# The second attention in products of 64 rows with queries masked block by block, and a bias term formed as a row

## What was changed

The masks for queries become four columns instead of two, one for each pair of heads that shares 64 rows. Projected queries are stored unmasked, and VectorE makes a masked copy of 512 queries for each block ahead of it (`queries1`). Scores then use 64 rows for each head, values are split into two products of 64 rows that swap halves of the array, and the fill products likewise go in pairs of 64 rows, two outputs at a time; the value projections of two 512-column tiles are now made together in every odd block. In each step the first value halves now go ahead of the scores of two steps later, and the second halves behind them. New semaphores order the halves. The first two score products no longer wait for the last evictions of the projections. The bias term becomes one row: products of 64 rows with the bias column as weights and 512 columns of `Wo` moving, in block 27; SyncE takes the row through DRAM into a column layout, and VectorE adds `bo` in block 30.

```diff
@@ -206,7 +207,9 @@
     VW = NTT * 1040
     V1 = at("V1", VW, BF16, R_Y)
     K1 = at("K1", 2 * T, BF16, R_TU)
-    Q1 = [at(f"Q1{i}", 4 * 512, BF16, R_TU + 8192 + 4096 * i) for i in range(NT)]
+    Q1 = [at(f"Q1{i}", 2 * 512, BF16, R_TU + (8192, 10240, 12288, 20480)[i]) for i in range(NT)]
+    QT = [at(f"QT{i}", 512, BF16, R_TU + (14336 + 1024 * i if i < 4 else 22528 + 1024 * (i - 4)))
+          for i in range(6)]
     Y1 = [at(f"Y1{i}", 8 * 512, BF16, (R_XL, R_XL + 8192, R_WP, R_WP + 8192)[i]) for i in range(NT)]
...
@@ -637,8 +644,8 @@
             row += [("V", 4 * pr + j) for j in range(4)]
         if b in (7, 23):
             row = [("T", b // 16)] + row
-        if b == 28:
-            row = [("B", 0)]
+        if b == 27:
+            row += [("B", 0), ("B", 1)]
         FILL.append(row)
     FBASE = [sum(len(r) for r in FILL[:b]) for b in range(NB + 1)]
@@ -663,10 +670,10 @@
             plan = {2: 2, 6: 2, 9: 2, 12: 2}
         elif "V" in kinds:
             plan = {2: 2 if "T" in kinds else 1, 3: 2, 4: 3, 5: 3, 6: 4, 7: 4, 10: 4, 11: 4, 12: 4, 13: 4}
-        elif "GB" in kinds:
+        elif "B" in kinds:
+            plan = {2: 1, **{kt: 2 for kt in range(4, 12)}}
+        else:
             plan = {2: len(kinds)}
-        else:
-            plan = {kt: 6 for kt in range(2, 13)} if kinds else {}
         PLAN.append(plan)
     def pieces_before(b):
...
@@ -837,6 +845,10 @@
                 if kind == "V":
                     return e.matmul(px, x0s(c, a * 128, 128)[r:r + 64, :],
                                     WV[1][r:r + 64, c * 512:(c + 1) * 512], start=first, stop=last)
+                if kind == "B":
+                    return e.matmul(px[0:1, :], BV[r:r + 64, c:c + 1],
+                                    WO0[r:r + 64, c * 1024 + a * 512:c * 1024 + a * 512 + 512],
+                                    start=first, stop=last)
                 if kind in ("NK", "NQ"):
                     return e.matmul(px, BLK[r:r + 64, :],
                                     (KS if kind == "NK" else QS)[r:r + 64, a * 512:(a + 1) * 512],
...
@@ -895,17 +910,6 @@
                         e.wait_ge(t_tot, a + 1)
                         e.matmul(px[:, 0:1], ONES_F[:, :], RS1[:, :],
                                  start=True, stop=True).then_inc(af_mm, 1)
-                    else:
-                        e.wait_ge(d_wo0, 16 * NFC)
-                        e.wait_ge(d_bv, 16)
-                        for fc in range(NFC):
-                            for c in range(NFC):
-                                m = e.matmul(px[:, fc:fc + 1],
-                                             WO0[:, c * 1024 + fc * 128: c * 1024 + fc * 128 + 128],
-                                             BV[:, c:c + 1], start=(c == 0), stop=(c == NFC - 1))
-                                if fc + c < 2 * NFC - 2:
-                                    yield
-                        m.then_inc(af_mm, 1)
                     yield
             scores(0)
@@ -1031,8 +1035,7 @@
                     e.tensor_scalar_mul(THRV[:, 1:2], THRV[:, 0:1], -1.0)
                     e.drain()
                 else:
-                    e.tensor_add(BO2[:, :], px[:, 0:8], BO[:, :]).then_inc(f_ev, 1)
-                    e.drain()
+                    e.tensor_copy(BROW[0:1, a * 512:(a + 1) * 512], px[0:1, :]).then_inc(f_ev, 1)
             for b in range(NB):
                 if b > 0:
@@ -1041,6 +1044,10 @@
                     normalize(b - 3)
                 if b > 1:
                     reciprocals(b - 2)
+                if b == 30:
+                    e.wait_ge(d_bo, 32)
+                    e.tensor_add(BO2[:, :], BO2[:, :], BO[:, :])
+                    e.drain()
                 if b < 28 and b % NT in (1, 2):
                     nx = b // NT + 1
...
@@ -1147,6 +1154,14 @@
                             ).then_inc(d_rb[b % 2], 16)
             for b in range(NB):
+                if b == 28:
+                    e.wait_ge(f_ev, FBASE[28])
+                    e.dma_start(dram["den"][NB - 1:NB, :], BROW[0:1, :]).then_inc(d_bo, 16)
+                    e.wait_ge(d_bo, 16)
+                    e.dma_start(BO2[:, :], dram["den"][NB - 1].rearrange("(f p) -> p f", p=128),
+                                allow_slow_non_contiguous=True).then_inc(d_bo, 16)
+                    e.wait_ge(d_bo, 32)
                 e.wait_ge(po_ev, b + 1)
                 e.dma_start(dram["den"][b:b + 1, 0:512], TU[b % 3][64:65, 0:512]).then_inc(d_dn, 16)
                 e.dma_start(dram["den"][b:b + 1, 512:1024], TU[b % 3][0:1, 512:1024]).then_inc(d_dn, 16)
...
@@ -1336,12 +1348,23 @@
                 if g in (2, 4, 14, 16):
                     next(norm)
+        BLOCK = [(i % 2, i // 2) for i in range(16)] + [(2, p) for p in range(8)] + [(3, p) for p in range(8)]
+        def qt(b):
+            return QT[b % 4 if b < 16 else 4 + b % 2]
+        def queries1(e, b):
+            qc, p = BLOCK[b]
+            q0 = (p // 4) * 512
+            e.tensor_scalar_mul(qt(b)[:, :], Q1[qc][:, q0:q0 + 512], QM[:, p % 4:p % 4 + 1]).then_inc(u_q, 1)
         def qkv1_dve(e):
             e.memset(V1.rearrange("p (n f) -> p n f", f=130)[:, :, 64:66], 1.0)
             e.wait_ge(c_msk, 1)
-            e.reduce_sum(QM[:, :], HMASK.rearrange("p (r s) -> p s r", s=2), axis=AX.X)
+            e.reduce_sum(QM, HMASK.rearrange("p (a v) -> p v a", v=4), axis=AX.X)
             e.drain()
-            e.tensor_scalar_mul(QM[:, :], QM[:, :], 0.25)
+            e.tensor_scalar_mul(QM, QM, 0.25)
             e.drain()
             norm = norm_dve(e, 7)
             xsv = XS.rearrange("p (c q t) -> p c q t", q=4, t=4)
...
@@ -1350,10 +1373,8 @@
                 px = S[:, (g % 4) * 512:(g % 4) * 512 + 512]
                 e.wait_ge(j_mm, g + 1)
                 if j < 4:
-                    for s in range(2):
-                        q0 = (2 * s + j // 2) * 512
-                        i = e.tensor_scalar_mul(Q1[tc][:, q0:q0 + 512], px, QM[:, s:s + 1])
-                    i.then_inc(j_dve, 1)
+                    q0 = (j // 2) * 512
+                    e.tensor_copy(Q1[tc][:, q0:q0 + 512], px).then_inc(j_dve, 1)
                 else:
                     e.tensor_copy(v1_tile(tc, j), v1_psum(px)).then_inc(j_dve, 1)
                 if g in (5, 7, 15, 17, 19, 21, 23):
@@ -1363,6 +1384,10 @@
                     e.reduce_sum(xsv[:, 4 * h:4 * h + 4, i, :],
                                  XL[i][:, 2048 * h:2048 * h + 2048].rearrange(
                                      "p (c t k) -> p c t k", c=4, t=4), axis=AX.X)
+                if g == 23:
+                    e.drain()
+                    for b in range(3):
+                        queries1(e, b)
                 elif g == 31:
...
@@ -1403,14 +1427,19 @@
         NPIECES = {22: (8, 8), 23: (8,), 24: (8,), 26: (9, 9), 27: (8, 8, 9, 9), 28: (8, 8),
                    29: (9, 9), 30: (9, 9)}
-        def pieces_by(b, k):
+        def inserted(b):
             n = FIRST[b + 1] - FIRST[b]
-            total = 8 if b < 16 else 16 if b in SUMS or b in OGRP else 0
-            if n == 4:
-                return (0, 0, 4, 8)[k]
-            at = k - k % 2 if n > 8 else k
-            return min(total, -(-total * max(0, at - 1) // max(1, n - 3)))
+            if b == 0:
+                return {3: 1}
+            if b < 16:
+                return {2: 3, 3: 3, 4: 4, 5: 3, 6: 3} if b % 2 else {}
+            if b not in SUMS and b not in OGRP:
+                return {}
+            if n == 12:
+                return {k: 2 for k in range(2, 10)}
+            return {k: 2 if k % 3 == 1 else 1 for k in range(2, 14)}
         def v1_weights(tt, p, aa):
...
@@ -1428,46 +1457,116 @@
             m.then_inc(u_mm, 1)
             yield
+        def values_pair(e, pool, n):
+            tc, x0 = 2 + n // 4, (n % 4) * 128
+            for turn in range(2):
+                if turn == 1:
+                    e.wait_ge(u_turn, n + 1)
+                for c in range(NFC):
+                    for o in range(2):
+                        r = 64 * ((turn + o) % 2)
+                        m = e.matmul(pool[:, o * 512:(o + 1) * 512],
+                                     XL[tc][r:r + 64, c * 512 + x0:c * 512 + x0 + 128],
+                                     WV1[o][r:r + 64, c * 512:(c + 1) * 512],
+                                     start=(c == 0 and turn == 0), stop=(c == NFC - 1 and turn == 1))
+                    if c == NFC - 1 and turn == 0:
+                        m.then_inc(u_turn, 1)
+                    if c < NFC - 1 or turn == 0:
+                        yield
+            m.then_inc(jf_mm, 2)
+            yield
...
+        def pairs_ahead(b):
+            return sum(1 for a in range(b) if (a < 16 and a % 2) or a in SUMS or a in OGRP)
         def att1_pe(e):
             def scores(i):
                 b, kt = STEP[i]
                 qc, p = BLOCK[b]
-                t, s = p // 4, p % 2
+                t = p // 4
```

(170 more changed lines are left out.)

## The computation

```python
# layer 0: softmax attention, 16 heads of 64, then a feed-forward part with ternary weights
x = x + softmax(q @ k.T / 8) @ v @ Wo.T + bo          # q, k, v from layernorm(x) @ Wqkv.T + bqkv
x = x + gelu(layernorm(x) @ tern(W1).T + b1) @ tern(W2).T + b2
# layer 1: linear attention, 16 heads, query and key of 16 features, values of 64
qf, kf = taylor_exp(q), taylor_exp(k)                 # [1, x/2, vec(x x^T)/(4 sqrt(2))], so that
A = tril(qf @ kf.T)                                   #   qf.kf = 1 + s + s*s/2 with s = q.k/4
x = x + (A @ v) / (qf . cumsum(kf)) @ Wo1
x = x + (silu(layernorm(x) @ wg.T) * (layernorm(x) @ wu.T)) @ wd.T   # int8-like weights / 127
```

## Where the time went without the edit

| what | value |
|---|---|
| time, median of 3 runs | 2205.0 us (2204.48 to 2209.01) |
| span of the profiled execution, slowest core | 2206.1 us |
| spans of the 8 cores | 2180.0 to 2206.1 us |
| TensorE busy | 2068.5 us, 94% |
| ScalarE busy | 1103.5 us, 50% |
| VectorE busy | 884.3 us, 40% |
| second attention | 1314 to 1674.6 us |
| one of its 16-step blocks (1582.0 to 1602.6 us) | 20.6 us, granted TensorE clock 0.83 |

### Profiler output for the unedited kernel

One profiled execution on the slowest core, in us unless ns is written; L12 is line 12 of the kernel. 1 busy time (PEld: TensorE's weight loads), 2 busy tenths in 40 slices (PEclk: granted clock), 3 DMA queues, 4 the chain that ended last, 5 costly groups with the idle time before them and its releaser, 6 DMA issues.

```text
span 2206.1 us, 33332 instructions; the slowest of 8 cores (2180.0 to 2206.1 us)
## 1 busy us (share of the span) xinstructions
PE 2068.5 (94%) x11464; PEld 894.2 (41%) x11464; DVE 884.3 (40%) x1194; ACT 1103.5 (50%) x1213; POOL 183.7 (8%) x296
## 2 busy tenths in 40 slices
PE   3999899889989999999999999999999999999999
PEld 1444444444433344444444443323223444444444
DVE  4555767666655640111111266634444331111111
ACT  1398898899889241222313127888893321001100
POOL 1111112221212000000000000000000000110001
PEclk8999999999989999999999999999999999999999
DMA  8346546674656655656574401212011944954437
GB/s 100 66 133 178 139 133 169 183 188 142 195 180 206 163 127 145 148 147 140 153 153 96 77 1 31 66 39 40 16 35 35 121 64 71 144 76 76 71 53 110
DMA packets 311726, 243.11 MB, mean 110 GB/s; under 512 B 207760, under 2 KB 273296, under 8 KB 311440
## 3 DMA queue, kind: packets, MB, share of 16 engines
q0 software_dynamic: 112448, 147.87, 32.2%
q1 hardware_dynamic: 199120, 93.12, 17.3%
HBM read 270.83 MB, written 25.69 MB: 134 GB/s over the span
## 4 chain that ended last, share of the span: by engine, by line
PE 77%; ACT 8%; DMA 3%; DVE 3%; issue 3%; DVEq 1%; ACTq 0%; SPq 0%; POOL 0%; POOLq 0%
PE S L1687 15%; PE G L1218 10%; PE S L1206 10%; PE G L1713 7%; PE G L820 6%; PE G L1467 6%; ACT P L945 6%; PE G L845 4%; PE S L1442 4%; PE S L796 3%; PE G L1423 2%; ACT PA L1536 2%; PE S L1174 2%; PE G L1489 1%; PE S L1311 1%
## 5 line engine op out<-in xcount | busy, mean ns | idle before, releaser
L945 ACT ACTIVATE P<-S,NEGC 128x1024 bf16<-128x1024 f32 x512 | 543.6, 1112 | 67.6 <-PE S L796 59.7
L820 PE MATMUL G<-P,V 64*128 64x512 bf16 x2040 | 392.8, 385 | 49.2 <-ACT P L945 40.4
L1536 ACT ACTIVATE PA<-S,CB 128x1024 bf16<-128x1024 f32 (+1 forms) x320 | 297.8, 987 | 56.4 <-PE S L1442 53.5
L1725 ACT ACTIVATE MASK<-S 128x512 bf16<-128x512 f32 x96 | 57.4, 598 | 365.1 <-PE S L1687 365.0
L1230 ACT ACTIVATE HID<-S,B 128x512 bf16<-128x512 f32 x128 | 86.9, 686 | 281.9 <-PE S L1206 281.6
L820 PEld LDWEIGHTS G<-P,V 64*128 64x128 bf16 x2040 | 124.6, 93 | 250.5 <-issue 222.8
L1218 PE MATMUL G<-HID,W2S 128*128 128x512 bf16 x1024 | 221.7, 379 | 4.5 <-ACT HID L1230 4.5
L1206 PE MATMUL S<-XL,W1S 128*128 128x512 bf16 x1024 | 222.5, 379 | 0.2 <-issue 0.2
L796 PE MATMUL S<-QP,KP 64*128 64x512 bf16 x1024 | 204.9, 383 | 1.1 <-PEq L537 1.1
L1687 PE MATMUL S<-XL,WGS 128*128 128x512 bf16 x768 | 182.8, 381 | 3.0 <-DMA WUS<-wu 2.8
L1467 PE MATMUL G<-PA,V 128*128 128x512 bf16 (+3 forms) x640 | 176.2, 358 | 6.8 <-DVE PA L1585 4.4
(11 more groups left out here) (183 smaller groups left out, 2023.8 us busy)
## 6 DMA issues: line engine op xcount, KB each, us to landing
WSL<-w POOLq DMA_DIRECT2D x128, 512.0 KB, 5.4
W1S<-w1b SPq DMA_DIRECT2D x32, 1024.0 KB, 5.4
W2S<-w2b SPq DMA_DIRECT2D x32, 1024.0 KB, 6.7
WGS<-wg POOLq DMA_DIRECT2D x12, 1024.0 KB, 9.0
WDS<-wd POOLq DMA_DIRECT2D x16, 768.0 KB, 8.6
WUS<-wu POOLq DMA_DIRECT2D x11, 1024.0 KB, 13.5
RB<-rden SPq DMA_DIRECT2D x64, 128.0 KB, 4.3
w1b<-WTB POOLq DMA_DIRECT2D x32, 256.0 KB, 3.6
```

The source lines that it names most:

```text
L820: m = e.matmul(G[b % 2][:, aa * 512:(aa + 1) * 512], V0[r:r + 64, v0:v0 + 128], P[i % 4][r:r + 64, aa * 512:(aa + 1) * 512], start=(kt == ...
L945: e.activation(P[i % 4][:, :], S[:, (i % 2) * 1024:(i % 2) * 1024 + 1024], AF.Exp, bias=NEGC[pr % 2][:, 0:1]).then_inc(s_exp, 1)
L1536: e.activation(P1[i % 4].rearrange("p (a f) -> p a f", a=2)[:, :, off:512], S[:, (i % 2) * 1024:(i % 2) * 1024 + 1024].rearrange("p (a f) ...
```

## Forecast, written ahead of the run

TensorE was taken to bound most second-attention steps, afterwards ScalarE, or VectorE in short blocks. Second attention and query eviction 43 us, bias row about 10: 2205 - 53 = 2152 us, 8 times in 10 between 2136 and 2176 us.

## Measured

The kernel now needs 1.2% less time.

The changed kernel takes 2183.1 us (median; 2180.2 in its fastest run), the one before 2207.0 us in the same comparison: a ratio of 0.9882, 95% interval 0.9859 to 0.9906. That is 24 us of the 53 us forecast, and 7 us above the range.

The account below looks back on a forecast made before the run.

Parts of the forecast that it names:

- The excess comes with going from 32 rows to 128 and back: Second attention, steps between plain projections: about 0.2 us of each 0.86 us stretch is lost to switching row counts.
- The bias term holds the first attention at 0.50; about 10 us go: First attention: bias term holds the granted clock at the 1.2 GHz level; forming it as a row saves about 10 us.
- should fit beside ScalarE: First attention: the bias term, as a row of 512 columns in the block before, was to fit beside ScalarE's work.
- The single query eviction gives about 3 us: Ahead of the second attention: evicting the queries once saves about 3 us.
- A 16-step block: 1.4 us each, and 4 us of clock: Second attention, eight 16-step blocks of 17.0 us, ScalarE busy 15.65: 11 us saved, some 4 us more from the clock.
- A 12-step block: 2 us each: Second attention, six 12-step blocks with projections, 13.6 us each, ScalarE busy 11.4: 12 us saved.
- A pair of short blocks falls from 13.2 to 11.6 us, 13 us for eight: Second attention, pairs of a 4-step and an 8-step block, VectorE busy 9.8 us: 1.6 us saved in each.
- The way to the other side, masked queries on VectorE's path: Second attention: each of 32 blocks waits 2 us for masked queries, 64 us back, 2216 us; slower given 0.04.

## Review

### Why the forecast had the direction and half the size

**The main cause of what was measured.** The kernel became 24 us faster (ratio 0.9882). The bias term formed as a row gives about 10 us of it: put alone into the kernel before, it gave 0.9953 (0.9935 to 0.9970), though by the median of the cores only 4 us were left of it where the second attention begins. The single query eviction gives 2 us. The second attention gives 11.6 us, from 360.3 to 348.7 us. Its twelve- and sixteen-step blocks with fill became 19 us shorter (83.0 to 76.9 us and 143.6 to 130.7 us), where the trace shows no more time lost between products of 32 and of 128 rows and the clock at 0.99 to 1.00 instead of 0.96 to 0.98. Its short blocks became 9 us longer (100.4 to 109.4 us), since the paired fill is copied out by VectorE ahead of masks that TensorE waits for: 10.1 us of such waits where there had been none, at a granted clock of 0.95 instead of 1.00.

**"The excess comes with going from 32 rows to 128 and back."** Right. A step with two fill products took 1.29 us and takes 1.08 us for the same columns, five pairs 0.215 us apart. The Trainium skill (TensorEngine Tiling (Array Packing), Key Properties) says that changing the tiling mode drains TensorE; the trace agrees, with 0.2 us for a step that went from 32 rows to 128 and back.

**"The bias term holds the first attention at 0.50; about 10 us go."** Right in size, and in the clock: in that stretch it is now 1.00, and ScalarE does 19 operations in 18 us where it did nine. That the row "should fit beside ScalarE" holds only in part: where it is formed, seven of ScalarE's operations took 10.3 us instead of the 7.2 us that they take at 1.02 us each, so some 3 us of the gain went there.

**"The single query eviction gives about 3 us."** About right: from the first projection of layer 1 to the first square it took 61.3 us and takes 59.3 us.

**"A 16-step block: 1.4 us each, and 4 us of clock."** Right: 12.9 us where 15 were forecast. **"A 12-step block: 2 us each."** Half: 6.1 us for six where 12 were forecast. With VectorE's order altered so that evictions go behind masks, the two gave 15.8 and 8.4 us.

**"A pair of short blocks falls from 13.2 to 11.6 us, 13 us for eight."** This is the step that failed: the pair went up to 14.0 to 14.5 us, 9 us more instead of 13 less, 22 of the missing 29 us. I had set the new bound by VectorE's busy time, 9.8 of 13.2 us, and asked how much work is added to it. VectorE's busy time hardly changed (69.3 to 71.6 us); what changed is when its work becomes ready and what stands ahead of what. The diff shows it: all fill of two blocks in steps 2 to 6 of one, a copy twice as wide, and that copy placed ahead of the last mask. VectorE idles 2.54 us for the fill, copies for 1.23 us, and TensorE waits 1.26 us for the mask behind. All such waits of the second attention went from 4.4 to 22.0 us.

Two runs show it. With only VectorE's order altered, evictions behind the masks, the waits fell to 9.1 us, the second attention to 337.6 us and the ratio to 0.9819 (0.9800 to 0.9838): 11 us of the stage were order alone, 6 us in the short blocks and 5 in the others. In the others the waits were gone. In the short blocks they fell only from 10.1 to 7.1 us, since the copy now stood ahead of the next block's masks; most of the 6 us there is the clock, back from 0.95 to 1.00, at which TensorE was busy 88.1 us instead of 92.5. With the same fill spread over both blocks of a pair, and each copy behind the masks, a pair took 13.0 us.

**The way to the other side, masked queries on VectorE's path.** It didn't come: with 26 of the 32 copies left out the second attention took 349.3 us against 348.7. The copies fall where VectorE would wait anyway, for ScalarE's squares (11.5 us in the short blocks with them, 13.4 without). Its premise was misread, too: in the short blocks before, ScalarE with 10.3 us was busier than VectorE with 9.8.

**What stays open.** No run brought a pair to 11.6 us; spread it is 13.0, with the order altered 13.4, and together the second attention takes 336.0 us where the forecast had about 320 (360 less 40). What holds the short blocks there is shown in part: with both changes together, on a core at the full clock, TensorE is busy 84.4 us in them instead of 93.7, but waits 13.6 us instead of 4.9, of which 10.3 for VectorE's copies and masks. Whether a better order would give these back, and what the new order of the value halves within a step is worth, was not tried. Whether 64-row products cost more on short tiles was not shown for the four-step blocks; beside fill they did not. Why the clock fell in the short blocks is not shown either.

The shorter second attention of the kernel with its fill spread did not show in the time: the time is that of the slowest core, and the cores enter the second attention 7 to 21 us apart. In the profiled executions of the two kernels that had the fill spread from the second block on, the slowest core also lost some 5 us to a late small transfer.

### What to carry to other kernels

When a change moves work into larger or later batches, price the order of the engine that takes the results, not its busy share: look for what stands behind the new wait in its program, and put whatever a busier engine needs next ahead of it. Then look one block further: a copy moved behind the last mask of one block stood ahead of the first masks of the next. A bound worked out from busy time holds only where that work is ready all along; in blocks of four and eight dependent steps it was not. And compare stages core by core: a stage 7 us shorter can be hidden in the time by cores that enter it at different times.

### What the runs showed of the hardware that was not expected

The granted clock fell in short blocks in which TensorE waited 1.26 us for a mask (0.88 over one 14.5 us pair, 0.95 over all of them). With VectorE's order alone altered it stayed at 1.00 over the same blocks on seven of eight cores, although 7.1 of the 10.1 us of such waits remained; the cause is open.

A small read of the denominators (4 KB), started 0.3 us behind the load of a whole weight matrix (`WO`, 2048 KB), kept VectorE waiting for 9.87 us; on a core of another run, started 0.5 us behind it, 9.50 us. In the other 62 core timelines of the eight kernels the read was started 0.1 to 3.5 us ahead of that load, and VectorE waited 0.2 us.
